# The first group of the experts taken straight through in two halves, with products of ones ahead of it

## The diff under test

Group 0 is taken out of the loops of PE, ACT and DVE and written out ahead of them. PE turns group 0, multiplies it up, turns group 1, and then multiplies group 0 down at once; group 1's up products come after that. A new semaphore after the first two inner blocks of the up products lets ACT start relu on the first 512 columns, and two more do the same between ACT and DVE and between DVE and PE. ACT's and DVE's one instruction of 1024 columns for `hid_hi` and `hid_lo` of group 0 becomes two of 512. `output_at` puts the output of group 0 into pass 1 instead of pass 2; pass 2 then has none, and from pass 3 on all is as before. On DVE the low parts of the weights are spread: expert 0's second half comes before group 0's `hid_lo`, expert 1's after it. `idle_products(4)` becomes 10, 5 more stand before the product `ps_count`, and 36 after it, ahead of the first turn. PE's other helpers (`turn`, `up`, `down`) and DVE's (`turned_low`, `gates_of`) hold the old loop bodies.

```diff
+        def output_at(i):
+            return 0 if i == 1 else i - 2 if i > 2 else -1
 # ACT
-            for i in range(-1, ALL_GROUPS + 2):
-                t, y = i + 1, i - 2
+            after(act, group_turned, 0)
+            act.copy(xgt_hi[:, 0, :], turned(0)).then_inc(xgt_high, 1)
+            act.wait_ge(up_half, 1)
+            act.activation(hid_hi[:, 0, 0:HALF], ps0[:, 0:HALF], ACT.Relu).then_inc(high_half, 1)
+            after(act, up_done, 0)
+            act.activation(hid_hi[:, 0, HALF:], ps0[:, HALF:], ACT.Relu).then_inc(hid_high, 1)
+            after(act, group_turned, 1)
+            act.copy(xgt_hi[:, 1, :], turned(1)).then_inc(xgt_high, 1)
+            for i in range(1, ALL_GROUPS + 2):
+                t, y = i + 1, output_at(i)
 # DVE
+            turned_low(0)
+            low_part(0, 1)
+            dve.wait_ge(high_half, 1)
+            dve.scalar_tensor_tensor(hid_lo[:, 0, 0:HALF], ps0[:, 0:HALF], 0.0, hid_hi[:, 0, 0:HALF].bitcast(F32),
+                                     ALU.max, ALU.subtract).then_inc(low_half, 1)
+            after(dve, hid_high, 0)
+            dve.scalar_tensor_tensor(hid_lo[:, 0, HALF:], ps0[:, HALF:], 0.0, hid_hi[:, 0, HALF:].bitcast(F32),
+                                     ALU.max, ALU.subtract).then_inc(hid_low, 1)
+            turned_low(1)
+            low_part(1, 0)
+            gates_of(0)
+            low_part(1, 1)
+            for i in range(1, ALL_GROUPS):
...
 # PE
                     centre_wi(1)
-                    idle_products(4)
+                    idle_products(10)
...
+            idle_products(5)
             after(pe, rank_taken, LAST)
             after(pe, earlier_ready, LAST)
             pe.matmul(ps_count, ones[:, :], earlier[:, 1 - LAST % 2, :], start=True, stop=True).then_inc(all_summed, 1)
+            idle_products(36)
...
+            turn(0)
+            after(pe, weights_low, 0)
+            after(pe, xgt_low, 0)
+            for k in range(IT):
+                ins = up(0, k)
+                if k == IT // 2 - 1:
+                    ins.then_inc(up_half, 1)
+            ins.then_inc(up_done, 1)
+            turn(1)
+            after(pe, weights_low, 1)
+            for k in range(IT):
+                if k == 0:
+                    pe.wait_ge(low_half, 1)
+                if k == IT // 2:
+                    after(pe, hid_low, 0)
+                ins = down(0, k)
+            ins.then_inc(down_done, 1)
+
+            for i in range(1, ALL_GROUPS + 2):
+                t, m, y = i + 1, i - 1, output_at(i)
...
-                if 0 <= m < ALL_GROUPS:
+                if 0 < m < ALL_GROUPS:
```

More of the change, by code:

```diff
@@ L197, in build @@
         ps_count = ps3[:, 912:912 + EXPERTS]
+        HALF = IT * PG // 2
+        def output_at(i):
+            return 0 if i == 1 else i - 2 if i > 2 else -1
         def turned(t):
@@ L249, in build @@
         yt_made, y_turned, down_done, y_made = map(sem, ("yt_made", "y_turned", "down_done", "y_made"))
+        up_half, high_half, low_half = map(sem, ("up_half", "high_half", "low_half"))
         x_q = x.rearrange("(q p k g) d -> q p k g d", p=P, k=2, g=G)
@@ L542, in _ @@
                     ins.then_inc(y_made, 1)
-                if 0 <= i < ALL_GROUPS:
+                if i < ALL_GROUPS:
                     after(act, up_done, i)
@@ L546, in _ @@
                     act.activation(hid_hi[:, i % 2, :], [ps0, ps1][i % 2][:, :], ACT.Relu).then_inc(hid_high, 1)
-                if 0 <= i < ALL_GROUPS and i % GROUPS < 2 and 1 < i // GROUPS + 1 < EXPERTS:
+                if i < ALL_GROUPS and i % GROUPS < 2 and 1 < i // GROUPS + 1 < EXPERTS:
                     high_part(i // GROUPS + 1, i % GROUPS)
@@ L821, in _, with turned_low, gates_of @@
                                         ps_count[:, :, None].broadcast_to([P, EXPERTS, SLOT_TILES]), ALU.is_lt), "filled")
-            for i in range(-1, ALL_GROUPS):
+            def turned_low(t):
+                after(dve, xgt_high, t)
+                dve.tensor_tensor(xgt_lo[:, t % 2, :], turned(t),
+                                  xgt_hi[:, t % 2, :].bitcast(F32), ALU.subtract).then_inc(xgt_low, 1)
+            def gates_of(e):
+                par = e % 2
+                dve.wait_ge(xg_loaded[par], 16 * (e // 2 + 1))
+                if e >= 2:
+                    after(dve, y_made, (e - 2) * GROUPS + GROUPS - 1)
+                dve.tensor_copy(gate[:, par, :], xg[:, par, :, ROW_GATE + e])
+                if e == 0:
+                    order.wait("filled")
+                dve.copy_predicated(token[:, e, :], filled[:, e, :],
+                                    xg[:, par, :, ROW_TOKEN].bitcast(I32)).then_inc(gates_made, 1)
@@ L824, in _ @@
+            turned_low(1)
[3 more added lines that the diff above has]
+            for i in range(1, ALL_GROUPS):
                 t = i + 1
                 if t < ALL_GROUPS:
[L826 to L829, removed]
+                    turned_low(t)
@@ L830, in _ @@
                     if t % GROUPS == 1:
[L831 to L850, removed]
+                        gates_of(t // GROUPS)
@@ L852, in _ @@
+                after(dve, hid_high, i)
+                after(dve, down_done, i - 2)
+                dve.scalar_tensor_tensor(hid_lo[:, i % 2, :], [ps0, ps1][i % 2][:, :], 0.0,
+                                         hid_hi[:, i % 2, :].bitcast(F32), ALU.max,
+                                         ALU.subtract).then_inc(hid_low, 1)
+                if i % GROUPS < 2 and 1 < i // GROUPS + 1 < EXPERTS:
+                    low_part(i // GROUPS + 1, i % GROUPS)
         @block.tensor
@@ L970, in turn_back, with turn @@
                 ins.then_inc(y_turned, 1)
-            for i in range(-1, ALL_GROUPS + 2):
-                t, m, y = i + 1, i - 1, i - 2
-                if t < ALL_GROUPS:
[L975 to L988, removed]
+            def turn(t):
+                e, g = t // GROUPS, t % GROUPS
+                if g < 2:
+                    pe.wait_ge((xg_begun, xg_loaded)[g][e % 2], 16 * (e // 2 + 1))
+                if g == 3 and e + 1 < EXPERTS:
+                    after(pe, weights_low, 2 * (e + 1))
+                else:
+                    after(pe, xgt_low, t - 1 if g == 2 else t - 2)
+                for q in range(PAIR):
+                    ins = pe.transpose(turned(t)[:, P * q:P * (q + 1)],
+                                       xg[:, e % 2, g * PAIR + q, 0:D], ident[:, :])
+                ins.then_inc(group_turned, 1)
@@ new lines, in up, with down @@
+            def up(i, k):
+                par = i // GROUPS % 2
+                bank = [ps0, ps1][i % 2][:, PG * k:PG * (k + 1)]
+                w_hi, w_lo = (w[:, par, P * k:P * (k + 1)] for w in (wi_hi, wi_lo))
+                pe.matmul(bank, w_hi, xgt_hi[:, i % 2, :], start=True, stop=False)
+                pe.matmul(bank, w_hi, xgt_lo[:, i % 2, :], start=False, stop=False)
+                return pe.matmul(bank, w_lo, xgt_hi[:, i % 2, :], start=False, stop=True)
+            def down(m, k):
+                par = m // GROUPS % 2
+                bank = ps3[:, 512 * (m % 2):512 * (m % 2) + PG]
+                h_hi, h_lo = (h[:, m % 2, PG * k:PG * (k + 1)] for h in (hid_hi, hid_lo))
+                w_hi, w_lo = (w[:, par, D * k:D * (k + 1)] for w in (wo_hi, wo_lo))
+                pe.matmul(bank, w_hi, h_hi, start=(k == 0), stop=False)
+                pe.matmul(bank, w_hi, h_lo, start=False, stop=False)
+                return pe.matmul(bank, w_lo, h_hi, start=False, stop=(k == IT - 1))
@@ L989, in _ @@
+            ins.then_inc(down_done, 1)
+            for i in range(1, ALL_GROUPS + 2):
+                t, m, y = i + 1, i - 1, output_at(i)
+                if t < ALL_GROUPS:
+                    turn(t)
+                if i < ALL_GROUPS:
+                    e = i // GROUPS
                     if i % GROUPS == 0:
@@ L996, in _ @@
                     for k in range(IT):
[L997 to L1001, removed]
+                        ins = up(i, k)
                         if k == 1 and 0 <= y:
@@ L1008, in _ @@
                     turn_back(y)
-                if 0 <= m < ALL_GROUPS:
-                    par = m // GROUPS % 2
+                if 0 < m < ALL_GROUPS:
                     if m % GROUPS == 0:
@@ L1014, in _ @@
                     after(pe, y_made, m - 2)
-                    bank = ps3[:, 512 * (m % 2):512 * (m % 2) + PG]
                     for k in range(IT):
[L1017 to L1021, removed]
+                        ins = down(m, k)
                     ins.then_inc(down_done, 1)
```

## What the kernel has to compute

```
x = x + xattn(layernorm(x), ctx)     # 16 heads of 8; keys and values l2-normalised per head, no softmax:
                                     # kv = K^T V per batch and head, result = Q kv
x = x + ffn(layernorm(x))            # experts
ffn: logits = x @ W_router.T + b_router; softmax; the best 2 of 8 experts per token
     every expert takes its first 1280 tokens (capacity) in token order
     hmid = relu(tokens @ experts_inter[e])        # 128 -> 512 inner rows
     out  = (hmid @ experts_out[e]) * gate         # 512 -> 128
     combined[token] += out                        # scatter-add
```

## The kernel as it stood

| what | value |
|---|---|
| median of 3 runs | 365.06 us (364.1 to 368.66) |
| the profiled execution | 364.86 us, span 363.0 us, mean granted clock 0.898 |
| busy over the span | PE 288.6 us (80%), DVE 226.3 (62%), ACT 217.3 (60%), POOL 221.3 (61%) |
| adds into the output, line 437 | 80, 123.4 us busy |
| scatters into the slots, line 397 | 96, 94.4 us busy |

### Its profile

How to read it: one execution, slowest core, us unless ns; L and a number is a source line. 1 busy time by engine, 2 the same in 40 slices (tenths; PEclk the granted TensorE clock), 3 DMA queues, 4 the chain that set the end, 5 groups by cost and what they waited for, 6 DMA issues and landing times. The chain is left out here.

```text
span 363.0 us, 6779 instructions
## 1 busy us (share of the span) xinstructions
PE 288.6 (80%) x2233; PEld 247.3 (68%) x2233; DVE 226.3 (62%) x898; ACT 217.3 (60%) x431; POOL 221.3 (61%) x197
## 2 busy tenths in 40 slices
PE   5999889797779789768189989699996969799600
PEld 4557666575557667556089989699896969699500
DVE  4688998989899898997454636335463535434200
ACT  1868877768686667762136766457664747547400
POOL 3000376077777777777106868686886868588682
PEclk9999889899996989895579999979999999989965
DMA  5802226061716231302362465464746455444341
GB/s 177 330 3 92 75 68 197 1 240 57 239 59 208 89 124 55 105 24 75 87 198 23 36 154 49 68 135 39 170 36 164 37 124 82 50 91 38 29 36 14
DMA packets 24130, 35.19 MB, mean 97 GB/s; under 512 B 4365, under 2 KB 16266, under 8 KB 24096
## 3 DMA queue, kind: packets, MB, share of 16 engines
q0 software_dynamic: 14592, 11.16, 21.5%
q1 hardware_dynamic: 8928, 23.27, 19.3%
q10 hardware_dynamic: 576, 0.33, 0.3%
HBM read 18.82 MB, written 17.10 MB: 99 GB/s over the span
## 5 line engine op out<-in xcount | busy, mean ns | idle before, releaser
L437 POOL DMA_INDIRECT out_dram<-y_sb,token x80 | 123.4, 1543 | 58.1 <-issue 33.7
L397 POOL DMA_INDIRECT slots_dram<-rows,place_no x96 | 94.4, 983 | 75.5 <-DVE place_no L763 46.9
L846 DVE SCALAR_TENSOR_TENSOR hid_lo<-ps,hid_hi 128x1024 fp32r<-128x1024 f32 x40 | 49.0, 1225 | 65.2 <-ACT hid_hi L546 65.2
L999 PE MATMUL ps<-xgt_hi,wi_hi 128*128 128x256 f32 x160 | 53.0, 331 | 0.0
L1019 PE MATMUL ps<-hid_hi,wo_hi 128*128 128x256 f32 x160 | 48.6, 304 | 0.5 <-DVE hid_lo L846 0.4
L1000 PE MATMUL ps<-xgt_lo,wi_hi 128*128 128x256 f32 x160 | 46.5, 290 | 0.0
L1001 PE MATMUL ps<-xgt_hi,wi_lo 128*128 128x256 f32 x160 | 46.3, 289 | 0.0
L1020 PE MATMUL ps<-hid_lo,wo_hi 128*128 128x256 f32 x160 | 45.8, 286 | 0.0
L1021 PE MATMUL ps<-hid_hi,wo_lo 128*128 128x256 f32 x160 | 45.7, 286 | 0.0
L546 ACT ACTIVATE hid_hi<-ps 128x1024 fp32r<-128x1024 f32 x40 | 41.0, 1026 | 6.6 <-PE ps L1001 4.2
L900 PE MATMUL ps<-wkv_sb,ct_sb 128*128 128x256 f32 x128 | 38.3, 401 | 8.1 <-ACT kvb L494 5.2
(11 more groups left out here) (120 smaller groups left out, 615.6 us busy)
## 6 DMA issues: line engine op xcount, KB each, us to landing
xg<-slots_dram SPq DMA_DIRECT2D x8, 576.0 KB, 4.0
out_dram<-rows SPq DMA_DIRECT2D x7, 576.0 KB, 5.8
x_sb<-x_dram SPq DMA_DIRECT2D x7, 512.0 KB, 4.2
ct_sb<-ctx_t_dram SPq DMA_DIRECT2D x7, 512.0 KB, 5.4
wi_sb<-w_in_dram SPq DMA_DIRECT2D x8, 256.0 KB, 4.2
wo_sb<-w_out_dram SPq DMA_DIRECT2D x8, 256.0 KB, 4.5
slots_dram<-rows,place_no POOLq DMA_INDIRECT x96, 2.3
out_dram<-y_sb,token POOLq DMA_INDIRECT x80, 3.3
```

What stands on the lines that cost most here:

```text
L397: pool.indirect_dma_start(slots[:, :], bass.IndirectOffsetOnAxis(ap=place_no[:, u % PLACES_RING, j:j + 1], axis=0), rows[:, c % ROWS_RING, ...
L437: pool.indirect_dma_start(out_parts, bass.IndirectOffsetOnAxis(ap=token[:, e, j:j + 1], axis=0), y_sb[:, e % 2, j, :], None, compute_op=AL ...
L846: dve.scalar_tensor_tensor(hid_lo[:, i % 2, :], [ps0, ps1][i % 2][:, :], 0.0, hid_hi[:, i % 2, :].bitcast(F32), ALU.max, ALU.subtract).the ...
L999: pe.matmul(bank, w_hi, xgt_hi[:, i % 2, :], start=True, stop=False)
```

## Measured

Change in run time: -0.63%.

The changed kernel took 363.71 us (median of 12 runs, 361.63 to 365.69) against 365.19 us before (12 runs, 364.06 to 368.66). The ratio to before is 0.9937, 95% interval 0.9911 to 0.9963. It is the recorded comparison of the two sets of runs and not the quotient of the medians, which is 0.9959; in the experiments it leaves out a run that is over 1.5% above the fastest of its kernel. The profiled execution took 364.51 us with a span of 362.5 us. The forecast was 364.0 us.

The account below looks back on a forecast made before the run. POOL's row of adds was taken as the bound from its first add on. Group 1's output 0.3 us earlier moves the third add 0.9 us earlier: 364.86 - 0.9 = 364.0 us, own range 363.4 to 364.5, 8-in-10 range 361.6 to 365.4.

Parts of the forecast that it names:

- The clock: PE's clock for group 0: products end at 176.5 to 177.8 us, PE idles, lower clock likelier; forecast's chance 0.49.
- rival B: Group 0 at clock 0.50 beyond 187.6: straight order gives back more than it gains, 0.8 us later, 365.7 us; chance 0.10.
- rival A: PE's clock stays up through the gap before the slots: third add 2.9 us earlier, 362.0 us; chance 0.33.
- Group 0's path: PE, ACT, DVE at the lower clock: relu half 0.58 us, low part half 0.68, down products end at 186.7.
- What the straight order gives back: Group 1's chain, no longer prepared under group 0's relu: 7.82 us against 5.12 before, 2.7 us given back.
- rival C: At POOL, the whole 5 us of the first add's lead reach the end: 359.8 us; chance 0.02.
- The hand-over to POOL: A waiting POOL add starts 0.85 us after ACT's output ends; third add at 195.4 us, 0.9 us earlier.
- From the third add to the end: POOL's later adds: groups keep their distance and expert boundaries move with POOL, so the 0.9 us lead is kept.

Follow-up runs that it names:

- second profile of the change: The changed kernel run again without further edits, against the kernel before: ratio 0.9945 (0.9921 to 0.9969).
- S: Not a run: the start of PE's first turn of slots in a profile, between 178.4 and 181.3 us; third adds are given relative to it.
- the products alone: The kernel before in its old order, with idle products set to 10, 5 and 36 as in the change: ratio 0.9975 (0.9945 to 1.0005).

## Afterwards

### Why the prediction was right

**The clock**: right for this profile. It rose during the products, at 172.9, they ran out at 176.3 and it fell at 179.7, ahead of the up products. I had 176.5 to 177.8 for their end, and gave the lower clock 0.49 plus rival B's share. That the profile caught this course is in part luck. The products' end and the idle stretch make it a matter of chance for each execution, as the second profile of the change shows; rival A as a whole (the clock up throughout group 0) appeared only with 60 or 80 products, with 80 at S + 13.6 against the 14.1 of its working.

**Group 0's path**: right to 0.15 us, and to 0.06 us when both are taken from S, which was 0.21 us later than in the kernel before. Down products ended at 186.57 + 0.28 = 186.85, I had 186.7 between 186.3 and 187.1. A relu half took 0.60 (taken 0.58), a low part half 0.69 (0.68).

**What the straight order gives back**: right. From the end of group 0's down products to the end of group 1's output it took 193.97 + 0.63 - 186.85 = 7.75 us against 7.82. The naive sum, rival C, is refuted by the 1.83 us bubble. The time alone would not have done it: C was priced with the first add of the upper clock, 5 us early, but the first add came 2.9 us early, and 2.9 us lies inside the ratio's interval below.

**The hand-over to POOL**: this term was mis-sized. I charged 0.85 us, read from the first add, for every add that waits. The first add showed 0.85 again (188.73 to 189.58), but the third started 194.87 - 194.60 = 0.27 us behind the output. What the first add waits for in the rest of its 0.85 us is not known. So the third add came at 194.87 and not at 195.4, and the lead was 1.35 and not 0.9 us.

**From the third add to the end**: a gap in the working. I took the lead to be kept. In the profile 1.35 became 0.31 at the last add: 0.36 and 0.49 us went into the two longer adds, the rest, 0.2 us, into hundredths at the seven expert boundaries. So the profile is only 0.35 us faster than that of before (364.51 against 364.86), and 0.5 us above the forecast of 364.0. Over the runs the medians differ by 1.5 us and the ratio says 2.3 us, 1.4 to 3.3. The forecast's own range, 363.4 to 364.5, holds the median, but the ratio's whole interval lies beyond the 0.5 to 1.3 us that were forecast: the direction and the path were right, the size was too small. What made up the rest is not known, since a timed run leaves no timeline. Two things that move from run to run are candidates: the courses of the clock, and the seven waits at the expert boundaries, which add up to 18.2 us in the profile before and 18.4 in that of the change, but to 17.6 with the products alone and 17.5 with 80 products.

**Rival B, slower**, needs down products to end after 187.56, and the clock at 0.50 beyond 187.6. The stay at the lower clock came, in the old order with 36 products and in the change's second profile (both to 188.5). Its price did not: that second profile had the third add at S + 16.6, 0.4 us earlier than before and not 0.7 to 1.0 later, since most of group 0's up products still ran at the upper clock and the hand-over took 0.27 and not 0.85 us. As a median B did not come.

### What to carry to other kernels

Where a serial queue sets the end, ask when its row of work can run without a bubble: here group 1's output counted, and cutting that group in halves as well brought the third add 1.0 us forward at either clock, in single profiles. Products that only keep a clock up have to end right before the real work in time, not in number: here 36 ended up to 3.13 us too early, and 80 ran past the slots in three of four profiles. Waits of 1.8 to 3.3 us, ahead of or inside the work, were followed by a fall in six profiles and not in one, so shorten those waits first.

### What I had not expected of the hardware

- An add issued by POOL is held while this DVE subtraction (128x512, both operands in SBUF, 0.68 us) runs, up to about 0.56 us behind its start (1.84 to 2.04 us instead of 1.54). The reverse shows too: where both start within 0.03 us, the add takes 1.54 and the subtraction 0.70 to 0.76 instead of 0.68.
- From the end of ACT's output to POOL's add it took 0.85 us for the first add of all and 0.27 us for the third, though POOL was waiting for both (the same two numbers in the kernel with 80 products: 186.76 to 187.61 and 192.63 to 192.90).
- Idle PE at the upper clock: the clock fell after 3.13 and 1.84 us (the two profiles of the change), 2.00 us (36 products, group 1 in halves) and 2.03 and 2.25 us (no halves), and in a wait of 3.31 us (old order with 36); after 2.53 us (old order with 80) it did not.
